# Attention context stage of a ViT kernel: three PSUM slots for turned tiles, exponentials an image ahead

### What is the reference?

```python
def fake_quant(x):                       # per tensor
    scale = max(max(abs(x)), 1e-8) / 127
    return clip(round(x / scale), -127, 127) * scale
...
scores = fake_quant(einsum('bhqd,bhkd->bhqk', q, k) / sqrt(Dh))
attn = fake_quant(softmax(scores, -1))
ctx = einsum('bhqk,bhkd->bhqd', attn, v)
ctx = fake_quant(ctx.transpose(0, 2, 1, 3).reshape(B, S, D))
```

### What does the change do?

`ps_at` gets three slots, one for each group, and `ps_c` one in place of two. POOL takes 5, 5 and 1 tiles in place of 4, 4 and 1. ACT computes the exponentials of the next image ahead of this image's eviction (groups 0 and 1) and behind it (group 2), with a semaphore for each group. PE forms the previous image's context product between groups 0 and 1 in place of after group 1. DVE does its part of group 2 ahead of the eviction of group 0, and evicts group 1 after the next image's group 0 and the search. SyncE stores the context and loads the values one image later.

```diff
@@ -1045,7 +1045,7 @@
     nc, d, B = p.nc, p.dram, p.B
     T = 19
     FIRST, TILES = (0, 8, 16), (8, 8, 3)
-    POOLED = (4, 4, 1)
+    POOLED = (5, 5, 1)
     SHIFT = 128.0
     with ExitStack() as ctx:
         def sb(name, shape, dt=F32):
@@ -1062,12 +1062,13 @@
         cx = sb("cx", [128, 2, G * S])
         top, topall = sb("c_top", [128, B]), sb("c_topall", [128, 1])
         top1 = sb("c_top1", [128, 1])
-        ps_t = ctx.enter_context(nc.psum_tensor("ps_at", [P, 2, 2, 512], F32))
-        ps_c = ctx.enter_context(nc.psum_tensor("ps_c", [128, 2, 2, 512], F32))
+        ps_t = ctx.enter_context(nc.psum_tensor("ps_at", [P, 3, 2, 512], F32))
+        ps_c = ctx.enter_context(nc.psum_tensor("ps_c", [128, 2, 512], F32))
 
         n_loaded, vi_loaded = parity_sems(p, "c_n_loaded"), parity_sems(p, "c_vi_loaded")
         cx_stored = parity_sems(p, "cx_stored")
-        exp_ready, at_ready, at_turned = p.sem("c_exp_ready"), p.sem("at_ready"), p.sem("at_turned")
+        exp_ready = [p.sem(f"c_exp_ready{k}") for k in range(3)]
+        at_ready, at_turned = p.sem("at_ready"), p.sem("at_turned")
         atT_by_act, atT_by_dve = p.sem("atT_by_act"), p.sem("atT_by_dve")
         at_by_pool, af_placed = p.sem("at_by_pool"), p.sem("af_placed")
         pick_ready, context_ready = p.sem("c_pick_ready"), p.sem("context_ready")
@@ -1098,22 +1099,28 @@
                     load_n(b, b)
                     load_vi(b, b)
 
+                def store(b, par):
+                    sp.wait_ge(cx_copied, done(b))
+                    sp.dma_start(row(d["ctx"], b), cx[:, par, :]).then_inc(cx_stored[par], 16)
+
                 def body(b, par, left):
                     if left >= 2:
-                        sp.wait_ge(exp_ready, done(3 * b + 2))
+                        sp.wait_ge(exp_ready[2], done(b))
                         load_n(b + 2, par)
-                        sp.wait_ge(context_ready, done(b))
-                        load_vi(b + 2, par)
-                    sp.wait_ge(cx_copied, done(b))
-                    sp.dma_start(row(d["ctx"], b), cx[:, par, :]).then_inc(cx_stored[par], 16)
-
-                images(sp, B, body)
+                    if not is_first(b):
+                        store(b - 1, 1 - par)
+                    if left and not is_first(b):
+                        sp.wait_ge(context_ready, done(b - 1))
+                        load_vi(b + 1, 1 - par)
+
+                images(sp, B, body, lead=2)
+                store(B - 1, (B - 1) % 2)
                 for s in cx_stored:
                     sp.wait_ge(s, 8 * B + 16)
 
             @block.scalar
             def _(act):
-                give(act, (exp_ready, 2), (cx_copied, 2), (atT_by_act, 2))
+                give(act, *((s, 2) for s in exp_ready), (cx_copied, 2), (atT_by_act, 2))
 
                 def exps(b, par, k):
                     u = 3 * b + k
@@ -1123,14 +1130,14 @@
                         act.wait_ge(at_ready, u)
                         act.wait_ge(at_by_pool, u)
                     mine = slice(FIRST[k] * S, (FIRST[k] + TILES[k]) * S)
-                    nc.scalar.activation(ex[:, mine], n[:, par, mine], ACT.Exp, scale=p.col("neg_s_unit")).then_inc(exp_ready, 1)
+                    nc.scalar.activation(ex[:, mine], n[:, par, mine], ACT.Exp, scale=p.col("neg_s_unit")).then_inc(exp_ready[k], 1)
 
                 def evict(b, par):
 
                     act.wait_ge(at_turned, done(3 * b + 1))
                     act.wait_ge(context_ready, freed(b))
                     nc.scalar.activation(atT[:, par, 8:HEADS, :, 0:128].rearrange("p h m s -> p (h m) s"),
-                                         turned((par + 1) % 2, 0).rearrange("p (c s) -> p c s", s=128), ACT.Copy,
+                                         turned(1, 0).rearrange("p (c s) -> p c s", s=128), ACT.Copy,
                                          bias=-SHIFT).then_inc(atT_by_act, 1)
 
                 def copy_context(b, par):
@@ -1138,21 +1145,21 @@
                     act.wait_ge(context_ready, done(b))
                     act.wait_ge(cx_stored[par], landed(b, par))
                     act.wait_ge(cx_searched, freed(b))
-                    nc.scalar.copy(cx[:, par, 0:2 * S], ps_c[:, par, 0, 0:2 * S])
-                    nc.scalar.copy(cx[:, par, 2 * S:3 * S], ps_c[:, par, 1, 0:S]).then_inc(cx_copied, 1)
-
-                exps(0, 0, 0)
-                exps(0, 0, 1)
+                    nc.scalar.copy(cx[:, par, 0:2 * S], ps_c[:, 0, 0:2 * S])
+                    nc.scalar.copy(cx[:, par, 2 * S:3 * S], ps_c[:, 1, 0:S]).then_inc(cx_copied, 1)
+
+                for k in range(3):
+                    exps(0, 0, k)
 
                 def body(b, par, left):
-                    exps(b, par, 2)
+                    if left:
+                        exps(b + 1, 1 - par, 0)
+                        exps(b + 1, 1 - par, 1)
+                    if not is_first(b):
+                        copy_context(b - 1, 1 - par)
                     evict(b, par)
                     if left:
-                        exps(b + 1, 1 - par, 0)
-                    if not is_first(b):
-                        copy_context(b - 1, 1 - par)
-                    if left:
-                        exps(b + 1, 1 - par, 1)
+                        exps(b + 1, 1 - par, 2)
 
                 images(act, B, body, lead=2)
                 copy_context(B - 1, (B - 1) % 2)
@@ -1163,11 +1170,12 @@
                 pe.wait_ge(pick_ready, 1)
 
                 def turn(b, par, k):
-                    u, slot = 3 * b + k, (par + k) % 2
+                    u, slot = 3 * b + k, k
                     pe.wait_ge(at_ready, done(u))
                     pe.wait_ge(at_by_pool, done(u))
-                    pe.wait_ge(atT_by_dve, freed(u))
-                    if k == 0:
+                    if not is_first(b):
+                        pe.wait_ge(atT_by_dve, u)
+                    if k == 1:
                         pe.wait_ge(atT_by_act, before(b))
 
                     def turn_one(bank, to, t, m):
@@ -1196,23 +1204,23 @@
 
                 def context(b, par):
                     pe.wait_ge(vi_loaded[par], landed(b, par))
-                    pe.wait_ge(cx_copied, freed(b))
+                    pe.wait_ge(cx_copied, before(b))
                     pe.wait_ge(atT_by_dve, done(3 * b + 2))
                     pe.wait_ge(atT_by_act, done(b))
                     for g in range(G):
                         for m in range(2):
                             for j in range(J):
                                 h, at_h = J * g + j, (2 * j + g if g < 2 else 8 + j)
-                                mm = nc.tensor.matmul(ps_c[32 * j:32 * j + 32, par, g // 2, (g % 2) * S:(g % 2 + 1) * S],
+                                mm = nc.tensor.matmul(ps_c[32 * j:32 * j + 32, g // 2, (g % 2) * S:(g % 2 + 1) * S],
                                                       vi[:, par, (m * HEADS + h) * 32:(m * HEADS + h + 1) * 32],
                                                       atT[:, par, at_h, m, :], start=(m == 0), stop=(m == 1))
                     mm.then_inc(context_ready, 1)
 
                 def body(b, par, left):
                     turn(b, par, 0)
-                    turn(b, par, 1)
                     if not is_first(b):
                         context(b - 1, 1 - par)
+                    turn(b, par, 1)
                     turn(b, par, 2)
 
                 images(pe, B, body, lead=2)
@@ -1227,7 +1235,7 @@
                 def body(b, par, left):
                     for k in range(3):
                         u = 3 * b + k
-                        pool.wait_ge(exp_ready, done(u))
+                        pool.wait_ge(exp_ready[k], done(b))
                         if not is_first(b):
                             pool.wait_ge(at_turned, u)
                             pool.wait_ge(at_by_pool, u)
@@ -1254,7 +1262,7 @@
 
                 def attend(b, par, k):
                     u = 3 * b + k
-                    dve.wait_ge(exp_ready, done(u))
+                    dve.wait_ge(exp_ready[k], done(b))
                     if not is_first(b):
                         dve.wait_ge(at_turned, u)
                     for t in range(FIRST[k], FIRST[k] + TILES[k] - POOLED[k]):
@@ -1263,7 +1271,7 @@
 
                 def evict(b, par, k):
 
-                    slot = (par + k) % 2
+                    slot = k
                     dve.wait_ge(at_turned, done(3 * b + k))
                     dve.wait_ge(context_ready, freed(b))
                     if k == 0:
@@ -1299,16 +1307,15 @@
 
                 def body(b, par, left):
                     attend(b, par, 1)
+                    attend(b, par, 2)
                     evict(b, par, 0)
-                    attend(b, par, 2)
                     if left:
                         dve.wait_ge(at_by_pool, 3 * b + 2)
                         place_af(b + 1, 1 - par)
-                    evict(b, par, 1)
-                    if left:
```

(1 more changed line is left out.)

### Where does the old version spend its time?

One profiled execution on the slowest core, in us unless ns is written; L12 is line 12 of the kernel. 1 busy time (PEld: TensorE's weight loads), 2 busy tenths in 40 slices (PEclk: granted clock), 3 DMA queues, 4 the chain that ended last, 5 costly groups with the idle time before them and its releaser, 6 DMA issues. The chain is left out here.

```text
span 5274.7 us, 102371 instructions
## 1 busy us (share of the span) xinstructions
PE 2785.6 (53%) x24731; PEld 2183.0 (41%) x24731; DVE 4104.0 (78%) x7705; ACT 3396.0 (64%) x8434; POOL 1597.8 (30%) x3464
## 2 busy tenths in 40 slices
PE   5888864444222222222355555555565006999998
PEld 5777751111000000000245454454443005888887
DVE  5666669999999999999766666666644997888883
ACT  4666655555699999999555555555466774655663
POOL 5655531111101000101255555555500002333330
PEclk9999985555555555555555555555555557999998
DMA  5776767777322222222233333333287773222221
GB/s 194 250 243 242 247 196 196 193 193 194 109 85 86 85 86 83 85 88 86 68 96 94 99 93 97 93 97 95 91 238 227 209 200 97 72 72 72 79 73 48
DMA packets 421242, 692.59 MB, mean 131 GB/s; under 512 B 41696, under 2 KB 265056, under 8 KB 414688
## 3 DMA queue, kind: packets, MB, share of 16 engines
q1 hardware_dynamic: 414128, 614.82, 39.6%
q10 hardware_dynamic: 7056, 77.07, 3.9%
HBM read 379.64 MB, written 312.08 MB: 131 GB/s over the span
## 5 line engine op out<-in xcount | busy, mean ns | idle before, releaser
L945 ACT ACTIVATE ex<-n_out,sc 128x196 f32<-128x196 uint8 x2432 | 1073.6, 443 | 109.6 <-DVE n_out L1005 109.6
L1174 PE MATMUL ps_at<-identb,at 128*98 128x128 bf16 x4608 | 575.9, 313 | 559.1 <-POOL at L1079 550.3
L1174 PEld LDWEIGHTS ps_at<-identb,at 128*98 128x98 bf16 x4608 | 497.6, 200 | 638.9 <-issue 628.5
L904 PE MATMUL ps_s<-qki_in 16*128 16x196 bf16 (+1 forms) x3072 | 199.6, 358 | 936.3 <-DVE n_out L1005 925.6
L1079 POOL TENSOR_SCALAR at<-c_ex,af_now 128x196 bf16<-128x196 f32 x1152 | 593.4, 527 | 0.0
L1079 DVE TENSOR_SCALAR at<-c_ex,rowsum 128x196 bf16<-128x196 f32 x1280 | 401.9, 370 | 245.5 <-ACT c_ex L1126 245.5
L1005 DVE SCALAR_TENSOR_TENSOR n_out<-ps_s,sc,max 128x1568 uint8<-128x1568 f32 (+1 forms) x384 | 562.2, 1505 | 21.2 <-DVE max L994 21.2
L986 DVE TENSOR_REDUCE rowmax<-ps_s 128x8 f32<-128x1568 f32 (+1 forms) x384 | 543.6, 1443 | 7.6 <-PE ps_s L904 5.3
L1126 ACT ACTIVATE c_ex<-n_in,sc 128x1568 f32<-128x1568 uint8 (+1 forms) x384 | 497.1, 1334 | 26.2 <-DMA n_in<-scratch_n 26.2
L904 PEld LDWEIGHTS ps_s<-qki_in 16*128 16x128 bf16 (+1 forms) x3072 | 67.1, 113 | 1068.8 <-DVE n_out L1005 1030.1
L1132 ACT ACTIVATE atT<-ps_at 98x1024 bf16<-98x1024 bf16 x128 | 131.1, 1024 | 568.8 <-PE ps_at L1174 568.8
(11 more groups left out here) (260 smaller groups left out, 8167.7 us busy)
## 6 DMA issues: line engine op xcount, KB each, us to landing
xp<-in_x ACTq DMA_DIRECT2D x49, 1536.0 KB, 6.3
scratch_n<-n_out SPq DMA_DIRECT2D x128, 465.5 KB, 2.9
n_in<-scratch_n SPq DMA_DIRECT2D x128, 465.5 KB, 3.6
scratch_qk<-qk SPq DMA_DIRECT2D x49, 768.0 KB, 3.7
qkf<-scratch_qk SPq DMA_DIRECT2D x512, 73.5 KB, 2.9
scratch_qki<-qki_out SPq DMA_DIRECT2D x128, 294.0 KB, 2.7
qki_in<-scratch_qki SPq DMA_DIRECT2D x128, 294.0 KB, 2.8
scratch_ctx<-cx SPq DMA_DIRECT2D x128, 294.0 KB, 2.7
```

The lines of the kernel that those rows point to most:

```text
L945: ins = nc.scalar.activation(ex[:, slot, c * S:(c + 1) * S], n[:, par, col * S:(col + 1) * S], ACT.Exp, scale=p.col("neg_s_unit"), accum_o ...
L1174: return nc.tensor.transpose(turned(slot, bank)[:, to:to + 128], at[:, FIRST[k] + t, m * P:(m + 1) * P], p.identb[:])
```

### How fast was the old version?

| what | value |
| --- | --- |
| median of 3 runs | 5277.63 us (5274.87 to 5278.62) |
| profiled execution | 5276.52 us, span 5274.7 us |
| PE busy, whole span | 2785.6 us (53%) |
| DVE busy | 4104.0 us (78%) |
| ACT busy | 3396.0 us (64%) |
| POOL busy | 1597.8 us (30%) |
| one tile at L1079 | POOL 527 ns (x1152), DVE 370 ns (x1280) on average |
| one exponential of 8 tiles, L1126 | 1.59 us |
| context phase | from about 2.6 to 3.8 ms of the span |

### What happened to the run time?

Faster: a run takes 7.1% less time than it did.

The changed kernel took 4900.57 us (4900.07 to 4900.84, 4 runs), the one before 5276.38 us in the same comparison: a ratio of 0.9287, with a 95% interval of 0.9271 to 0.9303. That is 376 us less, or 2.94 us for each of 128 images. The profiled execution has a span of 4898.8 us.

The account below looks back on a forecast made before the run. A 9.7 us loop of waits paced the stage; afterwards a 6.6 us loop plus 0.4 us overlap gives 7.0 us an image. Saving 128 x (9.76 - 7.0) = 353 us, cut to 340: 4938 us, range 4860 to 5060.

Parts of the forecast that it names:

- The main cause: Context stage: the next image's exponentials run while POOL still works on this image, which takes them out of the 9.7 us loop.
- a loop of waits: Context stage before: eviction, exponentials, context copies, POOL's group 1, PE's group 1 and handover, together 9.7 us an image; no engine full.
- The new loop: Context stage after: DVE's placing of factors, POOL's group 0, PE's turning, DVE's eviction of group 0, 6.6 us an image.
- POOL's five tiles: POOL's group 0 after the change: 0.2 + 5 x 0.53 us, 2.9 us, priced at POOL's mean tile before.
- Its other terms: Rest of the 6.6 us: DVE's placing 0.3, PE's turning 0.2 + 1.94, DVE's eviction of group 0 1.3 us.
- The price of overlap: POOL and DVE overlap more; POOL's tile costs 0.41 to 0.61 us depending on that, so 0.4 us an image is added.
- 5.5 us of work: DVE's work per image after giving two tiles of 0.37 us away, from 6.27 us before.
- The larger share of POOL: POOL takes 11 tiles in place of 9, two more of 0.53 us: 5.26 + 1.05 = 6.3 us an image.
- The way to the other side: Context product, its single slot and the copy behind the second exponentials close a 9.9 us loop through PE, ACT, DVE; about 5295 us.
- 13 us in all: Part of the 353 us saving held back for DVE's waits on the context copy, leaving 340 us.

### Why was the prediction right, and which of its terms were mis-sized?

**The main cause held.** The prediction said that a loop of waits, not a full engine, paced the stage: ACT's eviction, the next image's exponentials, the copies, POOL's group 1 and the turning, 9.7 us an image. With ACT's old order alone put back in the changed kernel it took 5318.93 us, 0.9% more than before, and ACT and POOL again stood about 5 us an image for turning and exponentials. With the new order of the exponentials alone (and of SyncE's transfers) the kernel before came to 5017.87 us from 5271.88 us: 254 us of the 376 us. So exponentials an image ahead are the main cause, and the rest of the change, taken together, does not pay without them. The other parts pay on top: with the exponentials ahead, the third slot, the single context slot and the new orders of PE and DVE, at POOL's old share, bring the time from 5017.87 us to 4828.07 us, 190 us. With them went PE's wait of 1.3 us an image on the shared slot, ACT's of 1.7 us on the context product, and a hold of 1.6 us in a DVE multiplication in every image; no run parts the 190 us among them. POOL's larger share then gives back 0.0131 of the time of before, 69 us. TensorE's granted clock did not bring the main part: with the exponentials alone its mean in the stage was 0.56, and 0.54 before.

**The new loop was named rightly and sized 10% too long.** The prediction gave 6.6 us to placing, POOL's group 0, turning, eviction, placing. In the undisturbed images after it takes 6.02 us. The mis-sized term is POOL's five tiles: 5 x 0.53 us was forecast from POOL's mean before; they took 2.12 us. Its other terms were right within 0.15 us. Placing the factors ahead of DVE's other work took the eviction out of this loop and brought the kernel to 4849.79 us, 0.0089 of the time less. That fits a loop that cost time, but the same edit moved the time of contention from DVE to POOL (a POOL tile rose from 433 to 529 ns, a DVE tile fell from 489 to 372 ns), so it does not price the loop alone.

**The price of overlap was put on the wrong engine.** The prediction added 0.4 us an image because POOL's tile would be slower under more overlap, and gave DVE 5.5 us of work. POOL's tile became faster (433 ns, from 527 ns) and DVE's slower (489 ns, from 370 ns), and DVE was busy 6.41 us an image: its eight multiplications took 3.4 us, where the forecast left 2.4 us for them (3.1 us for ten before, less two of 0.37 us). The sum came out at 7.0 us an image, 6.76 us measured, since the loop was too long by 0.6 us and the slip of every second image by 1.5 us, 0.75 us on average, in which DVE is held beside POOL's row, was not foreseen at all; 0.4 us for overlap stood in its place.

**The larger share of POOL was taken as no loss, and was one.** The forecast only moved two tiles from DVE to POOL. With POOL's tiles of the three groups at four, four and one the ratio was 0.9156, with four, five and one 0.9107, with five, four and one 0.9232, with five, five and one 0.9287. The fifth tile of group 0 costs 0.0180 beside five in group 1 and 0.0076 beside four; the fifth of group 1 costs 0.0055 beside five in group 0 and saves 0.0049 beside four. With five and five the images take 6.02 and 7.52 us in turn; in the long ones DVE's five multiplications take 3.27 us in place of 2.10 us and start 0.57 us later behind the factors, and the eviction and the placing wait for them. One of the five is held for the length of POOL's row, 2.25 us. With four and five every image takes 5.99 us and DVE is full. The hold does not hang on the length of the row: with five and four tiles DVE was held 1.9 us beside a row of four in 30 of 115 images, and with four and five never beside a row of five. Why a DVE multiplication is held for POOL's whole row at one start and takes turns at another is open; no run here isolates it.

**The way to the other side did not come.** A loop of 9.9 us through the single context slot, the copy behind the exponentials and DVE's search was priced. The search stood 0.3 us an image for the copy (32.4 us over 118.4 images), which the forecast had allowed for with 13 us in all. But the wait is not spread evenly: it is 0.5 to 0.8 us in just the 59 images in which DVE was then held, and absent from the others. By an estimate from these rows, 0.5 us less would have brought DVE to its five multiplications ahead of POOL's row, as in the short images. With POOL's old share of four tiles in group 0, and four or five in group 1, neither the wait nor the hold appears. So a small form of this path may be what sets off the slip of 1.5 us. This is not shown: no run takes the wait away alone, and with five tiles in group 0 and four in group 1 the hold came behind a wait of only 0.1 us.

The predicted 4938 us stands 37 us over the 4900.57 us measured, inside the range. Part of this closeness is luck: 0.6 us too much for the loop and 0.35 us too little for overlap and slip cancelled in part.

### What carries over to other kernels?

Look for the engine that waits once an image for the same release and then starts the next image's first work: issuing that work ahead of the wait can bring most of the gain, and more buffers may bring nothing until it is done. Once the loop is gone, count what each engine must do, with the price of overlap from rows in which the two engines really meet, on both sides. A share moved between two engines that block each other has to be tried in each place: here one more tile in the first group, beside five in the second, cost 95 us (0.0180 of 5276 us), and one more in the second, beside four in the first, saved 26 us (0.0049).

### What did the runs show of the hardware?

DVE's and POOL's multiplications of f32 tiles in SBUF hold each other up, and either can be the one that pays. In the kernel before POOL's four, begun at 3011.09, took 2.45 us, one of them 1.24 us, while DVE's four took 1.00 us:

```profile
3011.43 1.00 DVE L1079 TENSOR_SCALAR at<-c_ex,rowsum 128x196 bf16<-128x196 f32 x4
```

In the changed kernel one DVE multiplication stood 2.25 us beside POOL's five. Undisturbed, three of DVE take 0.77 us and one of POOL 0.42 us; side by side they also take turns, at about 0.4 us for each of the pair, which slows DVE alone: POOL's five took 2.05 us so, and DVE's five 2.10 us. The start alone does not tell which of these comes. DVE was held when it began 0.07 to 0.14 us behind POOL's row (five tiles in group 0, four in group 1), 0.22 us and more behind it (changed kernel) and 0.28 to 0.44 us (exponentials alone), and took turns when it began 0.45 us behind it (four tiles of POOL in group 0, four or five in group 1). In the kernel before it began 0.34 us behind, and POOL's next tile was held instead. DVE's evictions from PSUM show none of this: 1.29 us for two with POOL at work, 1.28 us without. The Trainium skill, page "SBUF — State Buffer", section "SBUF: two separate sides", says that a GpSimd instruction and a DVE instruction in a mode that uses two ports share a port pair as an exclusive lock: the one that starts first has it for the whole instruction, and the other blocks. The traces agree that one blocks and does not merely slow down; here the block lasted over a row of POOL's instructions (2.25 us against 0.42 us for one). No run shows whether DVE's multiplications are in such a mode, or whether this lock makes the hold.

TensorE's granted clock was higher in the denser stage, 0.54 before and 0.70 after as the mean of the stretch, and 0.77 with four, four and one tiles: a mix of its two levels, 1.2 and 2.4 GHz (0.50 and 1.00). With four, four and one tiles 16 turnings took 1.07 us at a granted 1.00 in some images; in the changed kernel they took 1.91 us at 0.50. The images of the former kept 6.23 or 6.24 us at either level, since DVE was full. A faster PE bought nothing there.
